# Probabilities turned by VectorE and DMA in place of TensorE, in the first and the last group of heads

**Profiler page.** One profiled execution on the slowest core, in us unless ns is written; L12 is line 12 of the kernel. 1 busy time (PEld: TensorE's weight loads), 2 busy tenths in 40 slices (PEclk: granted clock), 3 DMA queues, 4 the chain that ended last, 5 costly groups with the idle time before them and its releaser, 6 DMA issues.

```text
span 175.3 us, 3104 instructions; the slowest of 8 cores (174.2 to 175.3 us)
## 1 busy us (share of the span) xinstructions
PE 167.9 (96%) x1120; PEld 154.6 (88%) x1120; DVE 104.2 (59%) x222; ACT 98.9 (56%) x184; POOL 110.7 (63%) x77
## 2 busy tenths in 40 slices
...
## 3 DMA queue, kind: packets, MB, share of 16 engines
...
## 4 chain that ended last, share of the span: by engine, by line
PE 86%; DVE 4%; DMA 4%; ACT 1%; SPq 1%; POOL 1%; issue 1%; DVEq 0%
PE ring L644 54%; PE scores L644 30%; DMA wq_raw<-in_stream 4%; PE ring L719 2%; DVE qk L1037 1%; POOL wq_s L541 1%; DVE shift L1015 1%; DVE stats L1005 1%; SPq L463 1%; DVE own_norm L1077 1%; DVE acc L1070 1%; PE ring L849 1%; SPq L338 0%; ACT wq_s L897 0%; ACT qT L951 0%
## 5 line engine op out<-in xcount | busy, mean ns | idle before, releaser
L644 PE MATMUL scores<-xT,qk 128*128 128x512 f32 (+3 forms) x288 | 55.1, 344 | 0.3 <-DVE qk L1037 0.3
L644 PE MATMUL ring<-pT,xn 128*128 128x512 f32 (+3 forms) x288 | 54.4, 344 | 0.0
L534 POOL TENSOR_TENSOR pT<-pT 128x1024 fp32r<-128x1024 f32 x18 | 43.0, 2410 | 16.4 <-ACT pT L891 16.3
L644 PEld LDWEIGHTS ring<-pT,xn 128*128 128x128 f32 x288 | 47.7, 188 | 6.3
L644 PEld LDWEIGHTS scores<-xT,qk 128*128 128x128 f32 x288 | 46.8, 189 | 5.5 <-DVE qk L1037 0.5
L883 ACT ACTIVATE turn<-scores,negmax 128x128 f32<-128x128 f32 (+7 forms) x32 | 23.6, 740 | 19.9 <-DVE negmax L976 19.7
L976 DVE CUSTOM_DVE_ANT_0 scores<-scores,mask 128x128 f32<-128x128 f32 (+7 forms) x32 | 24.4, 765 | 16.9 <-PE scores L644 16.6
L1037 DVE TENSOR_TENSOR uT<-ring,uT 128x512 fp32r<-128x512 f32 x16 | 11.0, 686 | 29.2 <-ACT uT L951 29.1
L951 ACT ACTIVATE uT<-ring 128x512 fp32r<-128x512 f32 x16 | 9.6, 598 | 24.9 <-PE ring L644 24.8
L989 DVE STREAM_TRANSPOSE turn<-turn 128x768 f32<-128x768 f32 (+7 forms) x24 | 18.4, 772 | 5.8 <-ACT turn L883 5.5
L891 ACT ACTIVATE pT<-pT 128x1024 fp32r<-128x1024 f32 x18 | 18.5, 1051 | 0.0
...
## 6 DMA issues: line engine op xcount, KB each, us to landing
...
```

The costliest lines, as they stand in the source:

```text
L534: pool.tensor_tensor(chunk(half, LO, c), f32(chunk(half, LO, c)), f32(chunk(half, HI, c)), ALU.subtract).then_inc(plo_ready, 1)
L644: mm = pe.matmul(dst, stationary(a), moving(m), start=(first and i == 0), stop=(last and i == len(kinds) - 1), skip_group_check=True)
```

**Old kernel.**

| what | us |
|---|---|
| times of 3 runs | 177.53, 194.74, 195.01 (median 194.74) |
| profiled execution, its own time | 177.09 |
| profiled execution, span of its slowest core | 175.3 |
| TensorE matmuls busy in that span | 167.9 (96%) |
| GpSimd busy | 110.7 (63%) |
| VectorE busy | 104.2 (59%) |
| ScalarE busy | 98.9 (56%) |

**Computes.**

```python
# x: (2, 1024, 256); 16 heads of 128; everything float32
h = layernorm(x)
q, k, v = h @ W_Q, h @ W_K, h @ W_V              # per head
p = softmax(causal(q @ k.T / sqrt(128)))
x = x + sum_over_heads((p @ v) @ W_O)
w = clip(round(W / (mean(abs(W)) + 1e-5)), -1, 1)  # ternary
return x + (layernorm(x) * gamma + beta) @ w.T + bias
```

**Patch.** Half 0 of group 0 leaves TensorE's transposes for flip, wave, high and low part, as the other groups have it. In the last group, half 1 becomes mixed: granules 4 and 5 go by flip and wave, granules 6 and 7 are still transposed on TensorE, out of the raw weight buffers of k and q. The orders of all five engines are new, among them the loads at the start, who subtracts the first halves of the q and k weights, and the number of warming matmuls (`warm`, 82 before and 86 after). The lists of ScalarE, VectorE and GpSimd are cut to their first lines.

```diff
 TENSOR = (
-    ("warm", 70), ("x", 4), ("warm", 7, 1), ("x", 0), ("q", 1, 0), ("q", 0, 0), ("qk", 3, 0), ("qk", 2, 0),
-    ("qk", 0, 0), ("qk", 1, 0), ("x", 1), ("warm", 5, 2), ("x", 2), ("s", 0, 0), ("s", 2, 0), ("x", 3), ("s", 3, 0),
-    ("s", 5, 0), ("t", 1, 0), ("s", 1, 0), ("t", 2, 0), ("q", 0, 1), ("s", 6, 0), ("t", 0, 0), ("s", 7, 0),
-    ("s", 4, 0), ("u", 0, 1, 0), ("qk", 1, 1), ("q", 1, 1), ("qk", 0, 1), ("u", 0, 0, 0), ("qk", 2, 1), ("qk", 3, 1),
-    ("q", 1, 2), ("s", 0, 1), ("s", 3, 1), ("s", 1, 1), ("q", 0, 2), ("s", 2, 1), ("s", 7, 1), ("s", 6, 1),
-    ("wsum",), ("u", 1, 0, 0), ("s", 5, 1), ("s", 4, 1), ("u", 1, 1, 0), ("qk", 3, 2), ("qk", 1, 2), ("qk", 2, 2),
-    ("q", 1, 3), ("qk", 0, 2), ("z", 1, 0), ("z", 0, 0), ("s", 0, 2), ("s", 3, 2), ("s", 2, 2), ("u", 0, 1, 1),
-    ("s", 1, 2), ("s", 5, 2), ("s", 7, 2), ("u", 0, 0, 1), ("o", 0), ("q", 0, 3), ("s", 6, 2), ("s", 4, 2),
-    ("qk", 1, 3), ("qk", 2, 3), ("u", 1, 0, 1), ("qk", 0, 3), ("u", 1, 1, 1), ("qk", 3, 3), ("z", 0, 1), ("s", 1, 3),
-    ("z", 1, 1), ("s", 0, 3), ("u", 0, 1, 2), ("s", 3, 3), ("o", 1), ("s", 6, 3), ("s", 2, 3), ("u", 0, 0, 2),
-    ("u", 1, 1, 2), ("s", 7, 3), ("s", 4, 3), ("u", 1, 0, 2), ("t", 7, 3), ("s", 5, 3), ("t", 8, 3), ("z", 0, 2),
-    ("t", 6, 3), ("t", 3, 3), ("z", 1, 2), ("t", 5, 3), ("t", 9, 3), ("t", 4, 3), ("u", 0, 0, 3), ("u", 1, 1, 3),
-    ("u", 0, 1, 3), ("u", 1, 0, 3), ("o", 0, 2), ("z", 0, 3), ("z", 1, 3), ("o", 1, 2), ("o", 1, 3), ("bw",),
-    ("xf", 1), ("o", 0, 3), ("ff", 1), ("xf", 0), ("ff", 0),
+    ("warm", 70), ("x", 4), ("warm", 16, 1), ("q", 0, 0), ("q", 1, 0), ("qk", 0, 0), ("qk", 1, 0), ("x", 0),
+    ("qk", 3, 0), ("qk", 2, 0), ("x", 1), ("s", 0, 0), ("s", 2, 0), ("x", 2), ("s", 3, 0), ("s", 5, 0), ("x", 3),
+    ("s", 1, 0), ("q", 0, 1), ("s", 7, 0), ("q", 1, 1), ("s", 6, 0), ("s", 4, 0), ("qk", 3, 1), ("qk", 0, 1),
+    ("qk", 1, 1), ("qk", 2, 1), ("q", 0, 2), ("q", 1, 2), ("s", 0, 1), ("s", 3, 1), ("s", 1, 1), ("u", 0, 0, 0),
+    ("s", 2, 1), ("u", 0, 1, 0), ("s", 6, 1), ("s", 7, 1), ("wsum",), ("s", 5, 1), ("u", 1, 0, 0), ("s", 4, 1),
+    ("u", 1, 1, 0), ("qk", 1, 2), ("qk", 2, 2), ("qk", 3, 2), ("qk", 0, 2), ("q", 1, 3), ("s", 0, 2), ("s", 3, 2),
+    ("z", 1, 0), ("s", 1, 2), ("s", 2, 2), ("z", 0, 0), ("s", 7, 2), ("u", 0, 0, 1), ("s", 6, 2), ("u", 0, 1, 1),
+    ("s", 4, 2), ("u", 1, 1, 1), ("s", 5, 2), ("q", 0, 3), ("u", 1, 0, 1), ("o", 0), ("qk", 0, 3), ("qk", 3, 3),
+    ("qk", 1, 3), ("qk", 2, 3), ("z", 1, 1), ("s", 1, 3), ("z", 0, 1), ("s", 3, 3), ("u", 0, 1, 2), ("s", 0, 3),
+    ("u", 0, 0, 2), ("s", 2, 3), ("u", 1, 1, 2), ("s", 4, 3), ("s", 5, 3), ("u", 1, 0, 2), ("s", 7, 3), ("s", 6, 3),
+    ("o", 1), ("z", 0, 2), ("t", 9, 3), ("t", 8, 3), ("z", 1, 2), ("u", 0, 1, 3), ("t", 7, 3), ("t", 6, 3),
+    ("u", 0, 0, 3), ("u", 1, 1, 3), ("u", 1, 0, 3), ("o", 1, 2), ("z", 0, 3), ("z", 1, 3), ("o", 0, 2), ("o", 0, 3),
+    ("bw",), ("xf", 0), ("o", 1, 3), ("ff", 0), ("xf", 1), ("ff", 1),
 )
 SCALAR = (
-    ("std", 4), ("std", 0), ("high", "q", 0, 1), ("x", 4), ("high", "q", 0, 0), ("x", 0), ("high", "k", 0, 1),
-    ("q", 1, 0), ("std", 2), ("q", 0, 0), ("high", "k", 0, 0), ("std", 1), ("qk", 3, 0), ("qk", 2, 0), ("std", 3),
-    ("qk", 0, 0), ("qk", 1, 0), ("x", 1), ("x", 2), ("exp", 0, 0), ("high", "o", 0), ("exp", 2, 0), ("x", 3),
-    ("high", "q", 1), ("exp", 3, 0), ("high", "k", 1), ("exp", 5, 0), ("exp", 1, 0), ("t", 1, 0), ("t", 2, 0),
...
+    ("std", 4), ("high", "k", 0, 0), ("rows", 4), ("high", "q", 0, 0), ("x", 4), ("high", "q", 0, 1), ("std", 1),
+    ("q", 0, 0), ("std", 0), ("q", 1, 0), ("high", "k", 0, 1), ("std", 3), ("qk", 0, 0), ("qk", 1, 0), ("x", 0),
+    ("qk", 3, 0), ("std", 2), ("qk", 2, 0), ("x", 1), ("high", "o", 0), ("exp", 0, 0), ("x", 2), ("exp", 2, 0),
+    ("high", "q", 1), ("exp", 3, 0), ("high", "k", 1), ("x", 3), ("exp", 5, 0), ("q", 0, 1), ("exp", 1, 0),
+    ("exp", 7, 0), ("q", 1, 1), ("high", "q", 2), ("exp", 6, 0), ("qk", 3, 1), ("exp", 4, 0), ("qk", 0, 1),
...
 )
 VECTOR = (
-    ("stat", 4), ("stat", 0), ("rows", 4), ("rows", 0), ("stat", 2), ("x", 4), ("x", 0), ("mask",), ("q", 1, 0),
-    ("rstd", 2), ("stat", 1), ("q", 0, 0), ("rstd", 1), ("stat", 3), ("qk", 3, 0), ("qk", 2, 0), ("rstd", 3),
-    ("qk", 0, 0), ("qk", 1, 0), ("x", 1), ("max", 0, 0), ("x", 2), ("max", 2, 0), ("max", 3, 0), ("x", 3),
-    ("max", 5, 0), ("max", 1, 0), ("flip", 5, 0), ("t", 1, 0), ("t", 2, 0), ("q", 0, 1), ("max", 6, 0), ("t", 0, 0),
-    ("flip", 6, 0), ("max", 7, 0), ("max", 4, 0), ("flip", 7, 0), ("flip", 4, 0), ("u", 0, 1, 0), ("qk", 1, 1),
...
+    ("stat", 4), ("mask",), ("rstd", 4), ("low", "k", 0, 0), ("stat", 1), ("low", "q", 0, 0), ("x", 4), ("stat", 0),
+    ("rstd", 1), ("q", 0, 0), ("rstd", 0), ("stat", 3), ("q", 1, 0), ("stat", 2), ("qk", 0, 0), ("qk", 1, 0),
+    ("x", 0), ("qk", 3, 0), ("qk", 2, 0), ("rstd", 2), ("x", 1), ("max", 0, 0), ("rows", 3), ("max", 2, 0),
+    ("flip", 0, 0), ("x", 2), ("max", 3, 0), ("flip", 2, 0), ("flip", 3, 0), ("max", 5, 0), ("x", 3), ("max", 1, 0),
+    ("flip", 5, 0), ("q", 0, 1), ("flip", 1, 0), ("max", 7, 0), ("flip", 7, 0), ("max", 6, 0), ("q", 1, 1),
+    ("max", 4, 0), ("flip", 6, 0), ("qk", 3, 1), ("flip", 4, 0), ("qk", 0, 1), ("qk", 1, 1), ("qk", 2, 1),
...
 )
 GPSIMD = (
-    ("clear", 1), ("low", "q", 0, 1), ("low", "q", 0, 0), ("low", "k", 0, 1), ("xnh", 0), ("low", "k", 0, 0),
-    ("rows", 1), ("rows", 2), ("rows", 3), ("xn", 0), ("xnh", 1), ("xn", 1), ("xnh", 3), ("low", "q", 1),
-    ("low", "k", 1), ("xn", 3), ("xnh", 2), ("xn", 2), ("split", "v", 0), ("clear", 0), ("low", "o", 0),
-    ("low", "q", 2), ("beta",), ("low", "k", 2), ("lop", 1, 2, 0), ("lop", 1, 3, 0), ("lop", 1, 0, 0),
-    ("lop", 1, 1, 0), ("low", "q", 3), ("lop", 0, 0, 1), ("lop", 0, 1, 1), ("low", "k", 3), ("low", "v", 1),
...
+    ("clear", 1), ("clear", 0), ("low", "q", 0, 1), ("rows", 1), ("rows", 0), ("low", "k", 0, 1), ("xnh", 1),
+    ("xnh", 0), ("xn", 1), ("rows", 2), ("xn", 0), ("xnh", 2), ("low", "q", 1), ("low", "k", 1), ("xn", 2),
+    ("xnh", 3), ("xn", 3), ("split", "v", 0), ("low", "q", 2), ("low", "o", 0), ("lop", 0, 1, 0), ("lop", 0, 0, 0),
+    ("low", "k", 2), ("lop", 1, 0, 0), ("lop", 1, 3, 0), ("lop", 1, 2, 0), ("beta",), ("lop", 1, 1, 0),
+    ("low", "q", 3), ("lop", 0, 1, 1), ("lop", 0, 0, 1), ("low", "k", 3), ("lop", 1, 2, 1), ("zlo", 1, 0),
+    ("low", "v", 1), ("lop", 1, 0, 1), ("lop", 1, 3, 1), ("lop", 1, 1, 1), ("lop", 0, 0, 2), ("tern",),
...
 )
 SYNC = (
-    ("x", 4), ("x", 0), ("load", "q", 0, 1), ("x", 2), ("load", "q", 0, 0), ("load", "k", 0, 1), ("pos",), ("x", 1),
-    ("load", "k", 0, 0), ("x", 3), ("load", "v", 0), ("load", "o", 0), ("load", "q", 1), ("load", "k", 1),
-    ("load", "q", 2), ("load", "k", 2), ("small",), ("load", "v", 1), ("wave", 1, 2, 0), ("wave", 1, 3, 0),
-    ("wave", 1, 0, 0), ("wave", 1, 1, 0), ("load", "q", 3), ("invout", 0), ("load", "k", 3), ("load", "o", 1),
-    ("wave", 0, 0, 1), ("wave", 0, 1, 1), ("wave", 0, 2, 1), ("wave", 0, 3, 1), ("invin", 0), ("invout", 1),
-    ("wave", 1, 3, 1), ("wave", 1, 1, 1), ("wave", 1, 2, 1), ("wave", 1, 0, 1), ("invin", 1), ("load", "v", 2),
-    ("wave", 0, 3, 2), ("wave", 0, 0, 2), ("wave", 0, 2, 2), ("wave", 0, 1, 2), ("load", "o", 2), ("invout", 2),
-    ("wave", 1, 3, 2), ("wave", 1, 2, 2), ("wave", 1, 1, 2), ("wave", 1, 0, 2), ("invin", 2), ("load", "v", 3),
-    ("wave", 0, 3, 3), ("wave", 0, 0, 3), ("wave", 0, 1, 3), ("wave", 0, 2, 3), ("load", "o", 3), ("invout", 3),
-    ("invin", 3), ("out", 1), ("out", 0),
+    ("x", 4), ("pos",), ("load", "k", 0, 0), ("x", 1), ("load", "q", 0, 0), ("load", "q", 0, 1), ("x", 0), ("x", 3),
+    ("load", "k", 0, 1), ("x", 2), ("load", "v", 0), ("load", "o", 0), ("load", "q", 1), ("load", "k", 1),
+    ("load", "q", 2), ("load", "k", 2), ("wave", 0, 1, 0), ("wave", 0, 3, 0), ("wave", 0, 2, 0), ("wave", 0, 0, 0),
+    ("small",), ("wave", 1, 0, 0), ("wave", 1, 3, 0), ("wave", 1, 2, 0), ("wave", 1, 1, 0), ("load", "q", 3),
+    ("invout", 0), ("wave", 0, 0, 1), ("wave", 0, 3, 1), ("wave", 0, 2, 1), ("wave", 0, 1, 1), ("invin", 0),
+    ("load", "v", 1), ("load", "k", 3), ("load", "o", 1), ("invout", 1), ("wave", 1, 2, 1), ("wave", 1, 0, 1),
+    ("wave", 1, 3, 1), ("wave", 1, 1, 1), ("invin", 1), ("load", "v", 2), ("wave", 0, 0, 2), ("wave", 0, 1, 2),
+    ("wave", 0, 2, 2), ("wave", 0, 3, 2), ("invout", 2), ("wave", 1, 0, 2), ("wave", 1, 2, 2), ("wave", 1, 3, 2),
+    ("wave", 1, 1, 2), ("load", "o", 2), ("invin", 2), ("wave", 0, 3, 3), ("wave", 0, 1, 3), ("wave", 0, 2, 3),
+    ("wave", 0, 0, 3), ("load", "v", 3), ("wave", 1, 1, 3), ("wave", 1, 2, 3), ("wave", 1, 0, 3), ("wave", 1, 3, 3),
+    ("invout", 3), ("load", "o", 3), ("invin", 3), ("out", 0), ("out", 1),
...
     assert list(zhi_no) == [i[1:] for i in JOBS if i[0] == "z"]
 
     by_tensor = {(TURNS[i[1]][0][0] // HALF, i[2]) for i in TENSOR if i[0] == "t"}
```

(115 more changed lines are left out.)

4 lines of the change are left out of this document (3 added, 1 removed), and 12 rows, old and new, of tables (SCALAR, VECTOR).

**Effect.** The edit cost 2.3% of the run time.

| | before | after |
|---|---|---|
| median of 6 runs, us | 177.45 | 181.57 (180.28 to 181.87) |
| ratio to before | | 1.0228, 95% interval 1.0188 to 1.0269 |
| slowest core of the profiled execution, us | 175.3 | 180.0 |
| fastest core | 174.2 | 173.9 |
| mean of the 8 cores | 174.8 | 177.3 |

The change makes the kernel slower by 2.3%, where 1.2% less had been forecast. (The median of 194.74 us told ahead of the prediction held two executions in which cores ran at a lower clock; comparisons leave such executions out.) The cores, which run the same instructions, now lie 6 us apart, where they lay 1.1 us apart, and the time is that of the slowest.

The account below looks back on a forecast made before the run. TensorE was taken to bound the kernel nearly everywhere: 177.1 us less 2.3 for 21 transposes, plus 0.2 for small waits, gave 175.0 us. Likely range 173.0 to 177.9; chance of slower by over 2% 0.10.

Parts of the forecast that it names:

- The saving: TensorE's chain: 21 of the 36 transposes of probabilities leave it, at 0.11 us each, worth 2.3 us.
- What is added lies beside TensorE: Other queues: two more rounds of 16 DMA issues, 9.2 us each, and GpSimd subtractions, at most about 2.4 us each.
- I count that as even: Start, first q product: its weight load is issued two issues (0.575 us each) later, but VectorE subtracts; no net change.
- Both fit, barely: Moved probabilities ready in time: group 0 about 18 us against 19, last group 16 against 17; each may cost a microsecond.
- The sentence on the slower side: Strongest way to slower: weights delay first scores 2 us, group 0's DMA probabilities arrive 2 us late; 179 us.

**Why the prediction was wrong.**

The forecast was 175.0 us and faster; the kernel took 181.57 us and is slower by 2.3%.

- **The saving was sized rightly.** 21 transposes at 0.11 us were to bring 2.3 us. The ten of group 0 bring 1.20 us at the small matmul on the weight sums near 54 us (`wsum`; in the new order it comes at 56.08 us with them, 54.88 without, means over the cores, the load of the last group's K weights early in both). The eleven of the last group bring 0.99 us, the new orders of that stretch included: from that matmul to the end it takes 119.35 us with the mixed half and 120.34 before.
- **The step that failed is "What is added lies beside TensorE", and the list of what is added.** The list had the two rounds of 16 DMAs that carry the moved probabilities, and GpSimd's subtractions, and found that they fit. It did not go over the entries that only change places in SyncE's list. There the load of the last group's K weights had moved from ahead of 16 probability DMAs to behind them and behind two 512 KB transfers: issued at 50.1 to 51.7 us before, at 65.2 to 68.4 us after. ScalarE takes its list in order and waited for it, 0.92 to 4.00 us on the eight cores, with the next exponentials behind, and TensorE, which waits for those, stood still for 2.7 us on the slowest core. With this one load put back the kernel took 1.0041 of before in place of 1.0228. **That load is the main cause: 1.9%, or 3.3 us.** The extra round of DMAs in group 0 is not the main one: with that round taken out and the load left late the kernel still took 1.0165, and with the load early the round makes no difference (1.0041 with, 1.0048 without). But it and the new start make the late place dear: in the kernel before, the same place in the queue cost only 0.4%, and the two together bring it 4.1 us later, 1.5 us the round and 2.6 us the start.
- **"I count that as even", of the start, was wrong too.** It had the load of the first q product's weights two issues later; by the rows the load that ended at 9.68 us was itself the fifth issue (2.97 us), and the fifth after the change goes out at 2.57 us on core 1. The fear was late q weights. In the profile of the changed kernel one of the eight cores waited over 0.5 us for them (2.2 us on core 3), with both edits (K load early, group 0 on TensorE) four did, 0.7 to 1.6 us. But the same products take 1.65 us longer to the matmul on the weight sums on the mean of the cores, and some 1.2 us longer on cores without that wait. With the K load early and group 0 on TensorE the kernel took 1.0048 of before with the new start and 0.9935 with the old one, so the start costs 2.0 us of the time.
- **"Both fit, barely", of the two moved rounds, held for them and not for what follows the first.** In group 0 the product of the moved probabilities took 2.30 us where the next one of the same size took 2.01, so about 0.3 us were lost there; in the last group no core's TensorE shows a wait for its moved probabilities. What was late were group 1's probabilities, a round further on. With the K load early ScalarE waited for them on six of the eight cores, up to 3.71 us, and TensorE on the slowest 2.27 us behind it; with group 0 back on TensorE it was three cores, up to 1.80 us. This fits what became of group 0's 1.2 us, won on the mean core at 55 us: 0.3 us are left of them in the mean span (174.9 against 175.2 us), and nothing in the time, 1.0041 with the saving and 1.0048 without.
- **The sentence on the slower side** named weights late for the first scores and probabilities late in group 0, and came to 179. It had the kind of cause, but it looked for both in group 0; the weights that cost most were those of the last group and the probabilities those of group 1, both waited for between 72 and 82 us.

The ledger in the time, from before (177 us): mixed last half (with the new orders behind 54 us) -1.15, new start +2.0, group 0 by DMA -0.1, late load +3.3; together +4.05 us, which is the 2.3% measured. Each entry is the difference of two runs in a chain from before to after, so they add up by the way they are made, and another order of the steps would share them out differently: with the load late, group 0 by DMA costs about 1.1 us (1.0228 against 1.0165). The -0.1 is within the noise.

On the chain of the slowest core the late load stands as one line, a DMA of 10.16 us (7.3 to 10.2 us on the eight cores); the same 512 KB landed in 4.4 to 5.9 us where they were issued ahead of the probability DMAs again. The Trainium skill, "DMA: Bandwidth & Descriptors", section "Queues, rings and completion order", says that on each DMA engine descriptors are consumed in ring order; by that rule a load's descriptors are taken up behind those put in ahead of it, and these landings agree. ScalarE's split of q, whose matmuls had ended at 74.1 us, began at 78.24 us, right behind the copy of the K weights. The Trainium skill, "TensorE: Matmul & The Clock Gate", section "Architectural detail: the array is 16× 32×32, not 1× 128×128", calls ScalarE's queue strictly first in, first out; the trace agrees.
